# A causal attention and gated feed-forward kernel on eight cores: host-laid weights, first queries by tiles of tokens, first rotations on VectorE

## The chip, the cores and the metric

One Trainium2 chip, eight cores, two dies of four. Each core computes one of the eight batch elements by itself; nothing is exchanged. The metric is the device time of one execution in microseconds, that of the slowest core. Engines are named as in the profile: PE (TensorE, its weight loads PEld), DVE (VectorE), ACT (ScalarE), POOL (GpSimd) and SP (SyncE, which issues most DMAs).

## The reference

All in float32. x is (8, 1024, 512). Positions are counted from 0 to 1023.

```
xn = layernorm(x)                                   # no gain, no bias, eps 1e-5
q = xn @ wq -> 32 heads of 16;  k, v = xn @ wk, wv -> 8 heads of 16
q, k = rope(q), rope(k)                             # pairs (even, odd) turned by cos and sin
p = softmax(causal(q k^T / 4));  s = (p v) @ wo     # four query heads share one k, v head
g = silu(xn @ (w_ffn * scale[:, None])^T + bias)
out = x + s * g
```

## The kernel before

**Tiles and halves.** The 1024 tokens are 8 tiles of 128 (T 0 to T 7) and two halves of 512. A step is one key-value head with its four query heads and one half of the queries: 16 steps. A slot z is one step and one tile of 128 keys: 96 slots; steps 0 to 7 have four slots, 8 to 15 have eight. In each slot PE computes scores (ST, L751) of the four heads, ACT their exponentials (L1085), POOL cuts the diagonal (L1175), and PE weighs the values two slots later (PV, L765).

**Ahead of the scores of a step** stand its row maxima: A units (11 for step 0) are queries-by-keys products on PE (L717, L722), reduced by DVE (L825); POOL splits the negated maxima in three bfloat16 parts (S, L1101), PE turns them (M, L733), DVE copies them (L838) and SP writes them into q_stack (MLOAD, L564). The bfloat16 products use three parts per number, so queries and keys go from `ev` through casts on ACT (PART, L1037) and remainders on DVE or POOL (SPLIT, L508) to `parts`, to DRAM (STORE, L520) and back in another layout (KLOAD, QLOAD).

**Prologue.** LN t (L850) gives mean and variance on DVE, POOL the power (L1095), NORM t (L861) the normed tile, PE turns it (T t, L740), and ACT or DVE (DVE_T) copies it to xn_T. Projections are jobs of four chunks C: K, E and O (even and odd parts of 16 query heads, index: half, tile), V, F t (feed-forward of tile t). A chunk is one of four 128-row parts of the contraction, in four strips of 32 output rows (`strips`, L635), each of 512 columns; K 0 alone has eight chunks of 256 columns. The order on PE is written out (PROLOGUE, L121): T 0, T 1, K, with T 2 and T 3 in it, E and O of both tiles, WT 0 and 1, V, WT 2 and 3, F 0, then six chunks of F woven with A of step 0, two chunks, M 0, and four chunks woven with six A units of step 1.

**Weights.** SP loads wk, wq and w_ffn in their own layout into unused buffers (raw_k, raw_q, raw_f). ACT places wk and wq, even and odd apart, in w_qk (place_weights, L984) and scales w_ffn (SCALE, L1038); PE turns w_ffn (WT, L743) and DVE copies it to w_f (L846).

**Rotation.** ACT copies a projection from its bank to `ev` (EVAC, L1003), and DVE (tiles m = 0, K, and m = 1) or POOL (m = 2 to 5) turns it in five operations (rope_step, L485; ROPE).

**Slots.** FILL (L144 to L149) spreads the second half's T, K, E, O, V and F over slots 0 to 31. ACT_SIDE, DVE_SIDE, POOL_SIDE and SP_SIDE (L264 to L312) list by slot what each engine does beside the scores; an engine runs its list in order. SP issues every DMA in order, starting with L591; a wait of SP holds all behind it.

## Time and profile before

| what | us |
|---|---|
| median of the runs shown (356.50 and 357.78) | 357.14 |
| the profiled execution, its own time | 356.24 |
| its slowest core's span (core 3) | 354.5 |
| spans of cores 0 to 7 | 353.5, 353.7, 354.3, 354.5, 352.8, 354.1, 344.3, 341.7 |
| PE, DVE, ACT, POOL busy on core 3 | 336.8, 253.8, 210.8, 140.8 |
| ACT: one cast of 128x1024; one copy of 128x512 | 1.04; 0.6 |
| ACT: places wk, wq; scales w_ffn | 1.2, 4.0; 2.8 |
| PE: WT, 16 transposes; DVE: their copies | 2.5; 2.6 |

A span runs from the first to the last instruction of a core. A row of the timeline gives start, duration, engine, line, operation, result and operands, count, and in brackets the idle time before it with what ended it. The granted clock (PEclk) is a share of TensorE's 2.4 GHz. A group of instructions merged in one row spans them all.

### The profile page before, as it was taken

To read this page: it belongs to the slowest core of one execution; us is meant where nothing else is said; L and a number is where in the kernel's file an instruction comes from. 1 tells how busy PE (TensorE), PEld (TensorE's weight loads), DVE (VectorE), ACT (ScalarE), POOL (GpSimd) and SP (SyncE) were. 2 spreads that over 40 slices of the span, in tenths; PEclk is the share of its full clock that TensorE was granted. 3 is DMA by queue.
4 is the path that set the end of the run, shared out by engine and by line. 5 is a ranking of instruction groups with operands and counts; after the bars stand their busy time and mean duration, and the time that the engine had idled before them with its cause. 6 is when DMAs were issued, how large, how long until landed. Compare 5 with 4: busy or idle time off the path is not lost.

```text
span 354.5 us, 13844 instructions; the slowest of 8 cores (341.7 to 354.5 us)
## 1 busy us (share of the span) xinstructions
PE 336.8 (95%) x6078; PEld 186.6 (53%) x6078; DVE 253.8 (72%) x449; ACT 210.8 (59%) x452; POOL 140.8 (40%) x206
## 2 busy tenths in 40 slices
PE   5999979979899999999999999999999999999994
PEld 4423635535567788545455555555555554543440
DVE  4579746745557777688799988787999999950126
ACT  3546121444465755745458657566697979698960
POOL 2313966250788988822320312322312121212342
PEclk9998868877888888888889999999999999999999
DMA  7997692662012405231021010020000000000003
GB/s 189 281 248 132 188 185 45 177 153 50 6 48 48 94 5 154 80 92 49 2 51 48 3 49 32 33 57 25 33 5 3 4 5 4 3 3 2 2 5 118
DMA packets 15922, 24.02 MB, mean 68 GB/s; under 512 B 3774, under 2 KB 10038, under 8 KB 15670
## 3 DMA queue, kind: packets, MB, share of 16 engines
q1 hardware_dynamic: 15862, 23.14, 25.9%
q8 instruction: 48, 0.79, 1.0%
q14 instruction: 12, 0.10, 0.1%
HBM read 16.90 MB, written 6.03 MB: 65 GB/s over the span
## 4 chain that ended last, share of the span: by engine, by line
PE 74%; SPq 8%; DMA 5%; ACT 5%; issue 3%; POOL 2%; DVE 2%; DVEq 0%; ACTq 0%; POOLq 0%
PE pp L638 29%; PE st L638 18%; PE o_ps L793 16%; PE pp L717 7%; ACT probs L1085 4%; DMA k_parts<-parts 3%; SPq L611 2%; PE pp L722 2%; SPq L604 1%; DMA q_parts<-parts 1%; DVE gate L928 1%; PE pp L788 1%; SPq L600 1%; DMA q_stack<-q_parts 1%; PE o_ps L788 1%
## 5 line engine op out<-in xcount | busy, mean ns | idle before, releaser
L1085 ACT ACTIVATE probs<-st 128x512 f32<-128x512 f32 (+3 forms) x384 | 169.1, 495 | 89.0 <-PE st L638 87.1
L825 DVE TENSOR_REDUCE mp<-pp 128x1 f32<-128x512 f32 (+3 forms) x297 | 181.6, 653 | 46.7 <-PE pp L722 33.0
L638 PE MATMUL st<-q_stack,k_stack 99*32 99x512 bf16 (+3 forms) x1536 | 140.6, 338 | 1.7 <-ACT probs L1085 1.6
L1175 POOL TENSOR_SCALAR_AFFINE_SELECT probs<-probs 128x512 f32<-128x512 f32 x64 | 40.6, 635 | 115.0 <-ACT probs L1085 114.9
L638 PEld LDWEIGHTS st<-q_stack,k_stack 99*32 99x32 bf16 x1536 | 58.7, 100 | 44.4 <-ACT probs L1085 26.0
L793 PE MATMUL o_ps<-probs,v_ones 128*32 128x512 f32 (+3 forms) x704 | 79.1, 506 | 0.0
L717 PE MATMUL pp<-k_stack,q_stack 96*32 96x352 bf16 (+9 forms) x916 | 72.6, 293 | 0.0
L722 PE MATMUL pp<-k_stack,q_stack 128*32 128x128 bf16 (+1 forms) x976 | 55.1, 208 | 0.0
L638 PE MATMUL pp<-k_stack,q_stack 96*32 96x512 bf16 x512 | 54.1, 391 | 0.1
L717 PEld LDWEIGHTS pp<-k_stack,q_stack 96*32 96x32 bf16 x916 | 37.4, 101 | 27.5 <-issue 13.8
L638 PE MATMUL pp<-xn_T,w_qk 128*32 128x512 f32 (+1 forms) x352 | 48.8, 657 | 0.7 <-ACT xn_T L1046 0.7
L722 PEld LDWEIGHTS pp<-k_stack,q_stack 128*32 128x32 bf16 x976 | 37.3, 102 | 20.5 <-issue 16.7
L638 PE MATMUL pp<-w_f,xn_T 128*32 128x512 f32 x256 | 41.2, 712 | 0.0
L638 PE MATMUL pp<-w_o,a_T 128*32 128x512 f32 x256 | 33.3, 593 | 0.2 <-DVE gate L928 0.2
L793 PEld LDWEIGHTS o_ps<-probs,v_ones 128*32 128x32 f32 x704 | 26.2, 114 | 5.1
L638 PEld LDWEIGHTS pp<-k_stack,q_stack 96*32 96x32 bf16 x512 | 17.0, 97 | 17.5 <-DVE mp L825 7.8
L638 PEld LDWEIGHTS pp<-xn_T,w_qk 128*32 128x32 f32 x352 | 13.0, 124 | 13.9 <-issue 12.1
L463 POOL TENSOR_TENSOR a_pair<-xn,r_sum 128x256 f32<-128x256 f32 x15 | 9.3, 620 | 24.9 <-DVE r_sum L889 24.9
L1037 ACT CAST parts<-ev 128x1024 bf16<-128x1024 f32 (+1 forms) x12 | 12.5, 1042 | 9.0 <-POOL ev L505 5.2
L882 DVE STREAM_TRANSPOSE xn<-o_sb 128x512 f32<-128x512 f32 (+1 forms) x17 | 11.4, 671 | 4.8 <-ACT o_sb L1059 4.7
L928 DVE SCALAR_TENSOR_TENSOR y_f<-pp,gate 128x512 f32<-128x512 f32 x3 | 2.1, 692 | 17.6 <-PE pp L638 17.6
L1098 POOL TENSOR_TENSOR rstd<-mean_var,minus_half 128x1 f32<-128x1 f32 x8 | 5.4, 677 | 22.6 <-DVE mean_var L859 22.6
(81 smaller groups left out, 279.5 us busy)
## 6 DMA issues: line engine op xcount, KB each, us to landing
q_stack<-q_parts SPq DMA_DIRECT2D x16, 192.0 KB, 3.7
q_parts<-parts SPq DMA_DIRECT2D x3, 768.0 KB, 5.2
x_t<-x SPq DMA_DIRECT2D x8, 256.0 KB, 8.8
q_stack<-q_parts SPq DMA_DIRECT2D x16, 128.0 KB, 3.6
out<-x_t SPq DMA_DIRECT2D x8, 256.0 KB, 2.1
probs<-L_attn_wq SPq DMA_DIRECT2D x1, 1024.0 KB, 10.2
cos_sin<-rope_q SPq DMA_DIRECT2D x2, 512.0 KB, 9.5
probs<-L_ffn_weight SPq DMA_DIRECT2D x1, 1024.0 KB, 14.0
```

The source lines that it names most:

```text
L463: queue.tensor_tensor(blocks(a_pair[:, pair % 2, :], cols)[:, :, side * HD:(side + 1) * HD], blocks(o_t[:, n % 2, :], cols)[:, :, 0:HD], r ...
L611: sp.dma_start(w_o[(2 * h + s) * HD:(2 * h + s + 1) * HD, :, :], wo_rows[s, h]).then_inc(wo_loaded, 16)
L638: mm = nc.tensor.matmul(to[j:j + 32, :], stationary[:, j:j + 32], moving, start=start, stop=stop)
L717: nc.tensor.matmul(to[j:j + STRIP, 0:own], q_stack[0:DATA_ROWS, n % QBUF, one], k_stack[0:DATA_ROWS, first // HALF, g, 0:own], start=True, ...
L722: mm = nc.tensor.matmul(to[j:j + STRIP, own:width], q_stack[:, n % QBUF, one], k_stack[:, first // HALF, g, None, own:own + STRIP].to_broa ...
L788: mm = nc.tensor.matmul(sums_of(g)[32 * h:32 * h + 32, a:b], v_ones[:, kt, s % KV, :], probs[:, z % PBUF, h, a - first:b - first], start=( ...
L793: mm = nc.tensor.matmul(o_ps[32 * h:32 * h + 32, first:first + n], v_ones[:, kt, s % KV, :], probs[:, z % PBUF, h, 0:n], start=(kt == 0), ...
L825: nc.vector.tensor_reduce(mp[:, n % 2, h:h + heads, column], got[:, 0:heads * width].rearrange("p (h k) -> p h k", h=heads), AX.X, ALU.max ...
L882: nc.vector.transpose(o_t[:, n % 2, cols], o_sb[:, n % 2, cols]).then_inc(o_turned, 1)
L1037: nc.scalar.copy(parts[rows, n % 2, part, :, :], ev[rows, n % 2, :, :]).then_inc(part_copied[n], 1)
L1085: nc.scalar.activation(probs[:, z % PBUF, h, 0:n], st[:, unit % ST_BANKS, 0:n], ACT.Exp).then_inc(exp_done, 1)
L1175: nc.gpsimd.affine_select(out=probs[:, z % PBUF, :, 0:P], in_=probs[:, z % PBUF, :, 0:P], pattern=[[0, R], [1, P]], compare_op=ALU.is_ge, ...
```

## The change

- **Weights.** The host lays out wq and wk in five tiles (even and odd apart), wo by rows and w_ffn transposed. The copies on ACT, WT on PE and their copies on DVE are gone. w_ffn's scale is now multiplied in by DVE (SCALE, four operations of 128x512) with a scale row spread over partitions. A chunk now takes every fourth feature (T reads `xn[:, n % 2, c::NC]`), which is how each weight's rows are read contiguously. wk's table has its own buffer, and the host puts the factor 1/4 in the queries' table.
- **First queries.** E and O of the first tile come ahead of K, by tiles of tokens: chunk c is tile c of the tokens, four matmuls of the whole array with 128 columns each. E, O, V and F 0 of the first half use the whole array instead of four strips (WHOLE_TILE). K is computed with its two halves of tokens in the two halves of the partitions, so its later operations are 128x256 instead of 64x512.
- **First rotations.** DVE turns tiles 1, 0 and 4 straight from the banks, in six operations (rope_banks, TURN); EVAC of them on ACT is gone. Tiles 2, 3 and 5 stay as they were.
- **Queues.** ACT issues STORE 1 (three parts) and QLOAD 0 itself; SP the rest. The load order is x 0 to 3, tile 0, w_v, tile 1, x 4, x 5, table, K's tile, its table, x 6, x 7, tiles 2 and 3, w_f, scale. Bias and w_o come later. KFIRST loads the keys of two heads first, and the other six follow.
- **Order.** Six chunks of F, not four, stand ahead of A 0, and two, not four, behind M 0. In the slots S s is put first in POOL's list, G 3 goes from slot 1 to 2, KLOAD 1, TABLE and WO are placed by slot. Warm matmuls: 38 ahead of T 0 (30 before), and nine ahead of E 0's first chunk.

```diff
-WARM = 30
+WARM = {("T", 0): 38, ("C", ("E", 0, 0), 0): 9}
-DVE_T = (2, 3)
+DVE_T = (2,)
-A0_CHUNKS, M0_AT = 6, 8
+F_AHEAD, A0_CHUNKS, M0_AT = 6, 12, 14
+BY_TILE = [("E", 0, 0), ("O", 0, 0)]
+_e, _o = (projection([job]) for job in BY_TILE)
+PROLOGUE = ([("T", 0), _e[0], ("T", 1), _o[0], ("T", 2), _e[1], ("T", 3), _o[1], _e[2], _o[2], _e[3], _o[3]]
+            + projection([("K", 0), ("E", 0, 1), ("O", 0, 1)]) + _v
+            + _f[:F_AHEAD] + woven(_f[F_AHEAD:A0_CHUNKS], a_units(0)) + _f[A0_CHUNKS:M0_AT] + [("M", 0)]
+            + woven(_f[M0_AT:], a_units(1)[:EARLY_A]))
+WHOLE_TILE = [("E", 0, 0), ("O", 0, 0), ("E", 0, 1), ("O", 0, 1), ("V", 0), ("F", 0)]
+TURNS = (1, 0, 4)
...
-POOL_SIDE[1].append(("G", HT - 1))
+POOL_SIDE[2].append(("G", HT - 1))
...
-    POOL_SIDE[A_END[s]].append(("S", s))
+    POOL_SIDE[A_END[s]].insert(0, ("S", s))
...
+SP_SIDE[3] += [("TABLE", 0), ("QEDGE", QBUF - 1), ("QLOAD", QBUF - 1)]
+for c in range(NC):
+    SP_SIDE[W_FIRST - 15 + 2 * c].append(("WO", c))
+SP_SIDE[STORE_SLOT[3] + 3].append(("KLOAD", 1))
...
+        def rope_banks(eng, m, step):
...
+            if step == 0:
...
+                wait_made(eng, job)
+                times(ev[:, b, 0, cols], got, table[:, 0, :]).then_inc(roped[m], 1)
+            elif step == 1:
+                times(turn[:, 0, 0, cols], got, table[:, 1, :]).then_inc(dve_read if i else roped[m], 1)
+            elif step == 2:
+                wait_made(eng, job)
+                times(turn[:, 0, 1, cols], got, table[:, 0, :]).then_inc(roped[m], 1)
+            elif step == 3:
+                times(ev[:, b, 1, cols], got, table[:, 1, :]).then_inc(dve_read, 1)
...
+            def whole(to, stationary, moving, start, stop):
+
+                return nc.tensor.matmul(to, stationary, moving, start=start, stop=stop)
...
+                    if job in BY_TILE:
+                        for i in range(NC):
+                            mm = whole(pp[:, bank, c * P:(c + 1) * P], w_qk[:, tile, i, :],
+                                       xn_T[:, i, c * P:(c + 1) * P], i == 0, i == NC - 1)
...
-            side(("LN", 0))
-            for t in range(1, HT):
-                side(("LN", t, 0))
-                side(("NORM", t - 1))
-                side(("LN", t, 1))
-            side(("NORM", HT - 1))
-            run([("T", 2), ("T", 3)], [])
...
+            for name in [("LN", 0), ("LN", 1), ("NORM", 0), ("LN", 2), ("NORM", 1), ("LN", 3), ("NORM", 2), ("NORM", 3)]:
                 side(name)
-            run([("WT", 0), ("WT", 1)], [])
-            side(("LN", 7))
-            run([("WT", 2), ("WT", 3)], [])
+            run([("T", 2)], [("LN", HT), ("LN", HT + 1)])
+            for m in (1, 0):
+                for step in range(6):
+                    rope_banks(dve, m, step)
+            for name in ([("SPLIT", 1, 0), ("SPLIT", 0, 0), ("SPLIT", 0, 1), ("SPLIT", 1, 1)]
+                         + [("SCALE", c) for c in range(NC)] + [("LN", t) for t in range(HT + 2, NT)]):
+                side(name)
...
+            for name in [("T", 0), ("T", 1), ("T", 3), ("PART", 1, 0), ("STORE", 1, 0), ("PART", 0, 0), ("PART", 0, 1),
+                         ("PART", 1, 1), ("STORE", 1, 1), ("QLOAD", 0, (0,)), ("EVAC", ("E", 0, 1)), ("STORE", 1, 2),
+                         ("EVAC", ("O", 0, 1)), ("QLOAD", 0, (1, 2)), ("EVAC", ("V", 0)), ("TANH", 0),
+                         ("PART", 2, 0), ("TANH", 1), ("PART", 2, 1), ("TANH", 2)]:
...
+            for name in ([("KEDGE", 0), ("QEDGE", 0), ("STORE", 0, 0), ("STORE", 0, 1), ("STORE", 0, 2), ("KFIRST", 0, (2,)),
+                          ("KFIRST", 0, (1,)), ("KFIRST", 0, (0,)), ("BIAS", 0), ("QEDGE", 1), ("QLOAD", 1), ("KEDGE", 1),
+                          ("KLOAD", 0), ("QEDGE", 2), ("QLOAD", 2), ("MLOAD", 0), ("QEDGE", 3), ("QLOAD", 3),
+                          ("STORE", 2), ("TABLE", 1), ("QEDGE", 4), ("QLOAD", 4)]):
                 side(name)
```

## Rows read from the trace of the kernel before

**Rows 1.** The view of the cores: span and mean granted clock.

```profile
core 3: 354.5 us, clock 0.910
core 7: 341.7 us, clock 0.990
```

**Rows 2.** Windows, core 3: length, busy time (instructions) by engine, PEclk, DMA share, GB/s.

```profile
48.00:50.00 2.00, 2.00 (x21) 0.77 (x17) 1.10 (x3) 0.94 (x2) 0.00 (x0) 0.50 1.14 212
...
100.00:120.00 20.00, 20.00 (x432) 14.49 (x425) 13.05 (x24) 12.47 (x28) 17.65 (x23) 0.81 0.33 79
...
140.00:180.00 40.00, 40.00 (x674) 20.61 (x670) 31.00 (x56) 21.92 (x52) 16.14 (x26) 0.81 0.22 56
```

**Rows 3.** Windows of core 7, the engines in the order PE, PEld, DVE, ACT, POOL.

```profile
100.00:120.00 20.00, 18.47 (x460) 11.72 (x451) 15.18 (x28) 13.88 (x30) 18.32 (x24) 1.00 0.33 68
...
140.00:160.00 20.00, 19.66 (x378) 11.24 (x374) 18.69 (x34) 12.84 (x32) 7.19 (x14) 1.00 0.25 74
```

**Rows 4.** Waits of PE, core 3, 66 to 80 and 80 to 100 us.

```profile
PE pp L733 <- POOL m_parts L1115: 1.8, 1, 1.8
...
PE pp L733 <- POOL m_parts L1115: 1.4, 1, 1.4
```

**Rows 5.** Timeline of core 3, prologue.

```profile
2.10 3.12 PEld L803 LDWEIGHTS o_ps<-ident 128*128 128x128 bf16 x30 [2.10 <-POOL ident L1151]
2.10 3.38 PE L803 MATMUL o_ps<-ident 128*128 128x128 bf16 x30 [2.10 <-POOL ident L1151]
...
5.06 0.69 DVE L854 BATCH_NORM_STATS2 stats<-x_t 128x6 f32<-128x512 f32 x1 [0.17 <-DMA x_t<-x]
...
5.67 0.53 DVE L866 TENSOR_SCALAR xn<-x_t,mean_var,rstd 128x512 f32<-128x512 f32 x1
...
6.25 1.12 PE L740 MATMUL pp<-ident,xn 128*128 128x128 f32 x4 [0.77 <-DVE xn L866]
...
7.66 0.69 DVE L854 BATCH_NORM_STATS2 stats<-x_t 128x6 f32<-128x512 f32 x1 [1.18 <-DMA x_t<-x]
...
47.19 0.23 PE L717 MATMUL st<-k_stack,q_stack 96*32 96x32 bf16 x3 [2.20 <-DMA q_stack<-q_parts]
```

**Rows 6.** Timeline of PE: core 0's first A unit, first scores of cores 0, 3.

```profile
47.20 0.23 PE L717 MATMUL st<-k_stack,q_stack 96*32 96x32 bf16 x3 [2.08 <-DMA q_stack<-q_parts]
...
64.51 0.43 PE L638 MATMUL st<-q_stack,k_stack 99*32 99x512 bf16 x1
...
65.74 0.43 PE L638 MATMUL st<-q_stack,k_stack 99*32 99x512 bf16 x1
```

**Rows 7.** Timeline of PE: V on core 7, WT and F 0 on core 3.

```profile
34.02 3.70 PE L638 MATMUL pp<-w_v,xn_T 128*32 128x128 f32 x128
...
33.85 1.25 PE L747 MATMUL pp<-ident,probs 128*128 128x128 f32 x8
...
40.58 4.41 PE L638 MATMUL pp<-w_f,xn_T 128*32 128x512 f32 x32
```

**Rows 8.** Groups of DVE by shape, core 3, 0 to 66 us.

```profile
L513 DVE TENSOR_TENSOR ev<-ev,parts 128x1024 f32<-128x1024 f32 x1 | 1.2, 1241 | 0.1
...
L493 DVE TENSOR_TENSOR turn<-ev,cos_sin 128x512 f32<-128x512 f32 x1 | 0.7, 693 | 0.0
```

**Rows 9.** The chain that ended last, core 3, 25 to 47 us: start, duration, what.

```profile
25.40 7.83 DMA k_parts<-parts
...
40.60 3.87 DMA q_parts<-parts
44.49 2.45 DMA q_stack<-q_parts
```

**Rows 10.** A window of core 2.

```profile
14.00:16.00 2.00, 2.00 (x16) 0.92 (x12) 2.00 (x2) 0.98 (x2) 1.58 (x1) 0.50 1.04 340
```

**Rows 11.** Timeline of POOL, core 3: the first half of G 3.

```profile
73.90 1.27 POOL L1131 TENSOR_TENSOR gate<-gate,y_f 128x512 f32<-128x512 f32 x1
```

More of the change, by code:

```diff
@@ L208 @@
 ORDER = PROLOGUE + [o for ops in SLOTS for o in ops] + TAIL
[L212 removed]
+SA_AT = {o: n for n, o in enumerate(o for o in ORDER if o[0] in ("T", "A", "M") and o not in ACT_T)}
 TURNED = {o: n for n, o in enumerate(ACT_T)}
@@ L270 @@
 IN_PARTS = (0, 1)
+TURNS = (1, 0, 4)
 for m in (3, 4, 5):
-    for job in TILE_JOBS[m]:
-        ACT_SIDE[JOB_END[job] + 1].append(("EVAC", job))
     r = JOB_END[TILE_JOBS[m][-1]] + 1
-    POOL_SIDE[r] += [("ROPE", m, 0)]
-    POOL_SIDE[r + 1] += [("ROPE", m, 1)]
-    POOL_SIDE[r + 2] += [("ROPE", m, 2)]
-    ACT_SIDE[r + 3] += [("PART", m, 0)]
-    POOL_SIDE[r + 3] += [("SPLIT", m, 0)]
-    ACT_SIDE[r + 4] += [("PART", m, 1)]
-    POOL_SIDE[r + 4] += [("SPLIT", m, 1)]
-    STORE_SLOT[m] = r + 6
-    SP_SIDE[r + 6] += [("STORE", m)] + ([("KLOAD", 1)] if m == 3 else [])
+    if m in TURNS:
+        for odd, job in enumerate(TILE_JOBS[m]):
+            DVE_SIDE[JOB_END[job] + 1] += [("TURN", m, step) for step in ((0, 1), (2, 3, 4, 5))[odd]]
+        slots = (r + 1, r + 2, r + 3, r + 4)
+    else:
+        for job in TILE_JOBS[m]:
+            ACT_SIDE[JOB_END[job] + 1].append(("EVAC", job))
+        for step in range(3):
+            POOL_SIDE[r + step].append(("ROPE", m, step))
+        slots = (r + 4, r + 4, r + 6, r + 6)
+    for part in range(2):
+        ACT_SIDE[slots[2 * part]].append(("PART", m, part))
+        POOL_SIDE[slots[2 * part + 1]].append(("SPLIT", m, part))
+    STORE_SLOT[m] = slots[3] + 1
+    SP_SIDE[STORE_SLOT[m]].append(("STORE", m))
 ACT_SIDE[0] += [op for op in ACT_T if op[1] >= HT] + [("TANH", HT - 1)]
-POOL_SIDE[1].append(("G", HT - 1))
+POOL_SIDE[2].append(("G", HT - 1))
 ACT_SIDE[JOB_END["V", 1] + 1].append(("EVAC", ("V", 1)))
@@ L659, in chunk @@
                 if kind == "F":
-                    pe.wait_ge(sa_free, SA_AT["WT", c] + 1)
-                    mm = strips(pp[:, bank, :], xn_T[:, c, k % HT * P:(k % HT + 1) * P], w_f[:, c, :], start, stop)
+                    pe.wait_ge(wf_scaled, c + 1)
+                    mm = times(pp[:, bank, :], xn_T[:, c, k % HT * P:(k % HT + 1) * P], w_f[:, c, :], start, stop)
                 elif kind == "V":
@@ L800, in _ @@
             for op in ORDER:
-                for _ in range(WARM if op == ("T", 0) else 0):
+                for _ in range(WARM.get(op, 0)):
                     nc.tensor.matmul(o_ps[:, 0:P], ident16[:, :], ident16[:, :], start=True, stop=True)
@@ L963, in _ @@
                 first = [("NORM", 6), ("NORM", 7)] if z == 0 else []
-                run(SLOTS[z], sorted(first + DVE_SIDE[z], key=lambda n: n[0] not in ("Y", "W", "WP")))
+                run(SLOTS[z], sorted(first + DVE_SIDE[z], key=lambda n: n[0] not in ("Y", "W", "WP", "TURN")))
             for name in DVE_SIDE[NZ]:
@@ L974, in _ @@
                 side(("WF", t))
+            for t in range(HT, NT):
                 if t not in POOL_FINAL:
```

444 lines of the change are left out of this document (229 added, 215 removed).

## The prediction

> **What bounds the kernel now.** I read the view of the cores first. The time is that of the slowest core, and six of eight cores span 352.8 to 354.5 us (the table of the profile) and core 3 has a mean granted clock of 0.91, while core 7 ends 12.8 us before it at 0.99 [rows 1]. The windows of core 3 say where: in the two windows of 100 to 120 and 140 to 180 us the granted clock is 0.81, between the levels of 1.2 and 2.4 GHz, and PE is busy all 60 us of them [rows 2]. Core 7, at 1.00, has PE at 18.5 of 20 and POOL at 18.3 in one of these windows and DVE at 18.7 in another [rows 3]: there other engines nearly bind. So on the cores that set the time TensorE is the bound in the slots (one slot is one step of 128 keys), and what moves the start of slot 0 moves the end.
>
> Then the waits of PE on core 3. Ahead of A 0 it is 2.2 us, for q_stack [rows 5]; between 66 and 80 one of 1.8 us and between 80 and 100 one of 1.4 us, both for POOL's m_parts (the maxima of steps 1 and 2) [rows 4]. Last the timeline of the prologue: T 0 begins at 6.25, A 0 at 47.19, slot 0 (its first scores) at 65.74 on core 3 and at 64.51 on core 0 [rows 5, 6]. From slot 0 to the end it is 354.5 - 65.7 = 288.8 us on core 3 and, with core 0's span of 353.5, 289.0 there.
>
> **The prologue, rebuilt.** Ahead of T 0 NORM 0 is moved behind LN 1: x 1 lands at 5.06 and its three operations take 0.69 + 0.18 + 0.15, with gaps until 6.2, and NORM 0 itself 0.53, so T 0 starts at about 6.8, not 6.25 (0.5 lost) [rows 5]. The 38 warm matmuls by the row of 30 in 3.38 take 4.3 us from 2.10, until 6.4: hidden in that wait. x 2 was behind wk and landed at 7.66; x 0 and x 1 are 1.28 apart, so it and x 3 now come near 6.4 and 7.7, tile 0 of the weights near 8.9 and tile 1, behind w_v, near 11.3. T 0 and its copy on ScalarE (0.57) end at 8.5, and the nine warm matmuls (1.0 us) between T 0 and E 0's first chunk lie under the wait for tile 0; if tile 0 came sooner they would cost up to 1.0.
>
> A chunk by tokens is four matmuls of 128 columns. The nearest rows: V's 16 such groups took 3.70 at clock 1.00, 0.23 each, and eight 128-wide transposes 1.25 at clock 0.81, 0.16 each [rows 5, 7]. That gives 0.92 a chunk at least; if each of the two halves of a float32 matmul showed its weight load (transposes at 0.155) it would be twice that. I take 1.0, by V. PE: T 0 6.8 to 7.9, E 9.0 to 10.0, T 1 to 11.1, then from 11.3 ten pieces more: T 2 and T 3 at 1.1 and seven chunks at 1.0, end at 20.5. Before, K's last chunk was done near 18.5 and T plus K were all of it; E and O are now done 5 us earlier than at their old end of 25.4. K behind them costs what it did, eight steps of 0.43: 24.0. E and O of the second tile, eight chunks at 1.05 (32 records of w_f in 4.41 are four chunks at clock 0.81 [rows 7]), end at 32.3; V at 4.4, 36.7; six chunks of F, 6.3: 43.0. The four WT (16 transposes, 2.5 us of PE, and 2.6 of DVE copies) are gone from this path [rows 7]. ScalarE loses six weight copies (1.2 + 4.0) and four scalings (2.8), which were hidden, and costs nothing now. So PE reaches A 0 at 43.0 instead of 45.0.
>
> Are the keys and queries there by then? DVE turns E and O from the bank, six operations at 0.69 [rows 8] from 19.5: 23.8. K follows with six of 256 columns. No row has that shape; between 0.15 (one column) and 0.69, nearer the upper, I take 0.42: 26.3. SPLITs are 1.24 for 1,024 columns [rows 8] and 0.69 for K's 512; with ScalarE's casts (1.04, 0.6) between them: SPLIT 1,0 to 27.6, 0,0 to 28.3, 0,1 to 29.6, 1,1 to 31.2. The last key store goes out at 30.3 and lands in 3.9 by the row of a queries' store (the 7.83 of before is that of two stores issued behind w_o); KFIRST needs as long again as a load of queries, 2.45 to 3.7: 38. ScalarE's queue issues STORE 1,2 at 31.4 and lands it at 35.9 by the row of 3.87; QLOAD 0's last two issue then, 1.8 us at most, and land in 2.45 to 3.7: 39 to 41 [rows 9]. Its own waits hold EVAC O 0,1 and EVAC V; both are ready to run by 33 and 37 and nothing needs them sooner. Their DMA issues, six at 0.6 to 1.8 us, take the place of the removed copies. A 0 then waits for PE, not for data: 43.0 against 47.2, and 1 to 2 us of slack is all the cover; without it, each us of the chain costs one.
> If the second queue moves no byte sooner, nothing changes in this sum, since the transfers are hidden behind PE: the Trainium skill ("DMA: Bandwidth & Descriptors", section "Issuing engines are not separate DMA queues") says that a second issuing engine saves only sequencer time. By that rule ScalarE's stores share the engines with w_f.
>
> From A 0 to slot 0 core 0 took 17.3 us and core 3 18.5, its clock at 0.50 from 48 to 50, after the wait for q_stack [rows 2, 6]. Four chunks of F stood ahead of A 0 and now six do, so two (2.1 us) leave this stretch: 15.2. Slot 0 at 58.2, that is 7.5 earlier on core 3. Against this stands the cold start: core 2 had 0.50 from 14 to 16 us [rows 10], which before was hidden by the wait for q_stack, and now lies on PE's path. Four chunks at half clock cost 3 to 4; on the slowest of eight I allow 1.0. **Prologue: 6.5 gained.**
>
> **The slots.** POOL's S 1 ran behind G 3 (two operations of 1.27 [rows 11]) and S 2 behind two of ROPE 3 of the same length. In both slots S is now put first (G 3 a slot later). Both waits of PE, 1.8 and 1.4, are shorter than what is moved away, so they go: 3.2, of which I count 2.8, as MLOAD 1 now stands behind STORE 2 and QLOAD 4 in SP's queue. TURN 4 puts six operations of 0.69 on DVE, 4.1 us, where core 3 has it at 13.05 of 20 [rows 2], and takes POOL's ROPE 4 away: covered; on a core at full clock near 140 us it would cost up to 4.1. WO, TABLE and KLOAD 1 are later but 10 slots or more ahead of their use, hidden.
>
> **Sum.** 354.5 - 6.5 - 2.8 = 345.2 span; 1.7 lie around the span (356.2 to 354.5): 346.9. The median shown is 0.9 over that execution: 347.8, and I say 347.5, 2.7% below 357.14. The measurement can tell about 2%, 350.0 and 364.3 being the lines.
>
> **Rivals.** (a) The new chain stalls or the clock falls: PE waits for weight tiles at 9 to 12 us, or for QLOAD 0, whose waits stand in ScalarE's own order. For: only 1 to 2 us of slack, and a wait of 2.2 was followed by 0.50. Against: the load of the DMA engines is less than before. 3 to 6 us of the gain go: 350 to 354. Chance 0.20.
> (b) The earlier start does not reach the end, because DVE or POOL bind in slots 8 to 31, as on core 7 [rows 3]; then only the wait of 3.2 and little else is kept, 352 to 356. Against: core 3's DVE is at 31.0 of 40 and its PE never idle. Chance 0.12.
> (c) More cores keep the clock at 1.00. Core 7 ended 12.8 sooner, so the slowest could come near 335 to 341. Six of eight were at 0.81 and their matmuls stay as dense. Chance 0.08.
> (d) Slower or level: strips become whole-array matmuls in E, O, V and F 0, and their weight loads show. By 0.155 less what full clock gives, some 0.125 for each of two halves: 32 by-token matmuls, 16 of V and 12 of 512 columns, 60 x 0.25 = 15 us of which half lies at 0.81, more than the 9.3 gained: 356.2 - 9.3 + 15 = 362. It decides against the change from 0.15 us a matmul upward. Against: 30 full-array warm matmuls took 0.113 each while the same number of loads were busy 3.12 us of the same 3.38 [rows 5], so loads run under matmuls. Chance 0.05.
> The Trainium skill ("TensorE: Matmul & The Clock Gate", section "The mechanism") has it that loads overlap running matmuls only when their row group differs; by that rule (d) would hold, and the row of warm matmuls contradicts it.
>
> My forecast has 0.55, 344 to 350. Faster by over 2%: 0.50 of it, 0.08 of (c) and 0.08 of (a), 0.66. Slower: 0.03, the upper end of (d). Within 2%: 0.31. The range 341 to 356 leaves out (c), most of (d) and a rest of (b), under 0.2.
>
> **What would show it.** Slot 0's first scores at 58 to 60 us; A 0 at 43 with no wait for q_stack over 1 us; E and O by tokens in 8 us, not 15; no wait of PE for m_parts between slots 0 and 10; from slot 0 to the end 286 us. A wait at A 0 proves (a), the same 289 behind slot 0 or more proves (b), a clock of 1.00 on core 3 proves (c), PEld not overlapping PE in V proves (d).

## The result and the profile after

The changed kernel takes 329.72 us (median of 11, 328.45 to 332.22) against 358.4 for the kernel before in the same comparison (median of 10, 356.5 to 359.49): ratio 0.918 [0.914, 0.9221]. The prediction was 347.5, with a range from 341 to 356.

The view of the cores of the changed kernel, four of its eight (span, mean granted clock):

```profile
core 0: 325.4 us, clock 1.000
...
core 3: 324.6 us, clock 0.992
...
core 5: 322.2 us, clock 1.000
core 6: 327.7 us, clock 0.994
```

No core has a mean near 0.90 any more. In the kernel before six of eight had 0.90 to 0.91, core 3 of [rows 1] among them. The profiled execution took 329.53. Windows of core 6, columns as in [rows 2]:

```profile
48.00:50.00 2.00, 1.82 (x50) 0.93 (x54) 1.48 (x3) 0.63 (x1) 1.92 (x3) 1.00 0.51 116
100.00:120.00 20.00, 17.71 (x511) 14.04 (x507) 14.00 (x26) 10.68 (x27) 14.35 (x20) 0.91 0.46 104
140.00:180.00 40.00, 39.28 (x789) 19.99 (x782) 37.62 (x70) 26.80 (x64) 10.52 (x22) 1.00 0.13 37
```

Against [rows 2]: the granted clock is 1.00 in the first and the last window, where it was 0.50 and 0.81, and 0.91 in the middle one, where it was 0.81. In the 40 us from 140 PE does 789 matmuls, not 674, DVE is now busy for 37.6 of the 40, and POOL has 10.5, not 16.1. The 0.91 has a cause in the trace, a stall of PE for which the profile names no releaser, and a stretch at 0.50 behind it:

```profile
115.19 0.22 PE L825 MATMUL pp<-k_stack,q_stack 128*32 128x96 bf16 x3 [2.29 <-issue]
```

```profile
116.00:118.00 2.00, 2.00 (x52) 1.97 (x48) 1.69 (x4) 1.25 (x3) 0.90 (x2) 0.50 0.26 74
```

All eight cores have this stall, at the same line between 110 and 116 us and 1.3 to 2.3 us long. On core 6, the slowest, it is longest. The timeline of PE on core 6, T 0 to the first scores, which answers to [rows 5] and [rows 6]:

```profile
6.13 0.68 PE L843 MATMUL pp<-ident,xn 128*128 128x128 f32 x4
...
8.54 1.13 PE L720 MATMUL pp<-xn_T,w_qk 128*128 128x128 f32 x8 [1.23 <-DMA w_qk<-wqk]
...
13.70 4.63 PE L720 MATMUL pp<-xn_T,w_qk 128*128 128x128 f32 x40
18.26 3.66 PE L761 MATMUL pp<-xn_T,w_qk 128*32 128x256 f32 x64
21.85 7.13 PE L720 MATMUL pp<-xn_T,w_qk 128*128 128x512 f32 x16
28.82 3.73 PE L720 MATMUL pp<-w_v,xn_T 128*128 128x128 f32 x32
32.40 3.60 PE L720 MATMUL pp<-w_f,xn_T 128*128 128x512 f32 x8
...
37.67 0.22 PE L825 MATMUL st<-k_stack,q_stack 128*32 128x128 bf16 x1
...
52.64 0.40 PE L715 MATMUL st<-q_stack,k_stack 99*32 99x512 bf16 x4 [0.69 <-DMA q_stack<-m_rows]
```

A 0 starts at 37.67 without a wait, 9.5 us before its start on core 3 in [rows 5], and slot 0 at 52.64, 13.1 before. Its waits for weights and POOL, over the whole span (total, times, longest):

```profile
PE pp L720 <- DMA w_qk<-wqk: 1.2, 1, 1.2
...
PE pp L836 <- POOL m_parts L1183: 0.7, 1, 0.7
```

So the span of 354.5 (core 3) became 327.7 (core 6), 26.8 less: 13.1 ahead of slot 0, and 13.7 behind it (288.8 before, 275.1 now). The second number is larger than anything that the change was expected to do in the slots (2.8).

**How the clock mixes into the number.** On other chips the kernel before ran in some executions with every core near the full clock (means of about 0.97 or more), and then took 345 to 349 us; where two or more cores fell to a mean of 0.90, it took 356 to 364, and once 384.8. Executions with a core below 0.925, per chip:

| chip | kernel before | changed kernel |
|---|---|---|
| chip of the result | all 10 at 356.5 or more; the profiled one has six cores at 0.90 | 0 of 11 above 332.3 |
| first chip of the experiments (e) | 0 of 5, but means of 0.93 to 0.99 | not run; four variants (e1 to e4) likewise, see there |
| second (f) | 4 of 7 | 0 of 4 |
| third (g) | 9 of 9 | 0 of 5 |
| fourth (h) | 1 of 7 | 0 of 4 |
| fifth (i) | 7 of 7 | not run |

With all cores near the full clock on both sides the ratio is 0.9525 [0.9436, 0.9614] on the second chip and 0.9478 [0.943, 0.9526] on the fourth: **about 17 us of the gain are the change's own, and some 11 are the clock that no longer falls.** The 11 are 288.8 on core 3 against 277.5 from slot 0 to the end, the mean of eight cores of the kernel before at near the full clock (f2, below). The trace of before held that level too: core 7, at 0.99, takes 276.8 from slot 0 (64.93) to its end (341.7).

### The profile page after: what moved, and what is told of

Its sections match the earlier page's. It is cut to its first block, busy times and chain, and to the rows that moved or that the text cites. A ratio compares the mean times of both kernels' runs of the same rounds, so it can differ in the third digit from the quotient of the medians.

```text
span 327.7 us, 13576 instructions; the slowest of 8 cores (322.2 to 327.7 us)
## 1 busy us (share of the span) xinstructions
PE 310.2 (95%) x5943; PEld 180.2 (55%) x5943; DVE 251.1 (77%) x457; ACT 197.2 (60%) x436; POOL 127.0 (39%) x200
## 3 DMA queue, kind: packets, MB, share of 16 engines
HBM read 17.16 MB, written 6.03 MB: 71 GB/s over the span
## 4 chain that ended last, share of the span: by engine, by line
PE 74%; DVE 8%; DMA 6%; ACT 5%; issue 4%; SPq 2%; POOL 0%; DVEq 0%; ACTq 0%
PE pp L715 24%; PE st L715 18%; PE o_ps L888 16%; PE pp L820 7%; DVE mp L920 4%; ACT probs L1153 4%; PE pp L720 2%; PE pp L761 2%; DMA bias_bc<-bias 2%; DMA w_qk<-wqk 2%; PE pp L825 1%; DMA k_parts<-parts 1%; PE pp L843 1%; DMA q_stack<-m_rows 1%; PE pp L883 1%
## 5 line engine op out<-in xcount | busy, mean ns | idle before, releaser
L715 PE MATMUL st<-q_stack,k_stack 99*32 99x512 bf16 (+3 forms) x1536 | 133.9, 327 | 1.9 <-ACT probs L1153 1.1
L888 PE MATMUL o_ps<-probs,v_ones 128*32 128x512 f32 (+3 forms) x704 | 75.7, 484 | 1.7 <-issue 1.7
L820 PE MATMUL pp<-k_stack,q_stack 96*32 96x352 bf16 (+11 forms) x916 | 66.9, 277 | 0.8 <-DVE mp L920 0.5
L825 PE MATMUL pp<-k_stack,q_stack 128*32 128x128 bf16 (+2 forms) x976 | 51.8, 201 | 2.3 <-issue 2.3
L820 PEld LDWEIGHTS pp<-k_stack,q_stack 96*32 96x32 bf16 x916 | 33.1, 97 | 25.5 <-issue 9.7
L825 PEld LDWEIGHTS pp<-k_stack,q_stack 128*32 128x32 bf16 x976 | 32.7, 97 | 19.3 <-issue 15.7
L715 PE MATMUL pp<-w_f,xn_T 128*32 128x512 f32 x224 | 29.5, 593 | 0.1
L715 PEld LDWEIGHTS pp<-k_stack,q_stack 96*32 96x32 bf16 x512 | 16.5, 95 | 17.7 <-DVE mp L920 7.9
L715 PE MATMUL pp<-xn_T,w_qk 128*32 128x512 f32 x128 | 17.6, 592 | 0.0
L720 PE MATMUL pp<-xn_T,w_qk 128*128 128x128 f32 (+1 forms) x80 | 15.1, 342 | 2.0 <-DMA w_qk<-wqk 1.2
L720 PEld LDWEIGHTS pp<-xn_T,w_qk 128*128 128x128 f32 x80 | 10.4, 192 | 6.0 <-issue 5.1
```

The lines of the kernel that those rows point to most:

```text
L715: mm = nc.tensor.matmul(to[j:j + 32, :], stationary[:, j:j + 32], moving, start=start, stop=stop)
L720: return nc.tensor.matmul(to, stationary, moving, start=start, stop=stop)
L820: nc.tensor.matmul(to[j:j + STRIP, 0:own], q_stack[0:DATA_ROWS, n % QBUF, one], k_stack[0:DATA_ROWS, first // HALF, g, 0:own], start=True, ...
L825: mm = nc.tensor.matmul(to[j:j + STRIP, own:width], q_stack[:, n % QBUF, one], k_stack[:, first // HALF, g, None, own:own + STRIP].to_broa ...
L888: mm = nc.tensor.matmul(o_ps[32 * h:32 * h + 32, first:first + n], v_ones[:, kt, s % KV, :], probs[:, z % PBUF, h, 0:n], start=(kt == 0), ...
```

## The experiments

Means over eight cores, from the profiled execution of each (A 0 and slot 0: their starts; i2: its four cores at the higher clock), for the kernels that are compared by them:

| | A 0 | slot 0 | slot 0 to end | span |
|---|---|---|---|---|
| f2 before | 48.1 | 64.8 | 277.5 | 342.3 |
| h1 before, w_o late | 44.6 | 60.3 | 277.1 | 337.4 |
| i1 before, w_ffn by host | 50.0 | 66.2 | 277.3 | 343.5 |
| i2 before, three parts | 47.4 | 62.5 | 279.1 | 341.6 |
| f1, h2 changed | 37.6, 38.0 | 52.6, 52.3 | 273.7, 272.4 | 326.3, 324.7 |
| f3 changed, strips | 44.1 | 59.6 | 271.8 | 331.4 |
| g3 changed, K first | 40.7 | 57.2 | 271.5 | 328.7 |
| f4 changed, whole array in the slots too | 37.8 | 53.4 | 279.6 | 333.0 |
| h3 changed, old list of POOL | 37.8 | 52.7 | 273.7 | 326.4 |
| h4 changed, one queue | 37.8 | 52.6 | 272.8 | 325.4 |

### First chip: four variants (e1 to e4)

On this chip every kernel had mean clocks of 0.93 to 0.99 on all cores; the kernel before took 349.4 (348.2 to 350.1). The unmodified changed kernel wasn't among the four, so they stand against each other only, and at clocks that differ from core to core; f3, h3 and h4 repeat three of them beside it.

e1, strips in place of the whole array:

```diff
-WHOLE_TILE = [("E", 0, 0), ("O", 0, 0), ("E", 0, 1), ("O", 0, 1), ("V", 0), ("F", 0)]
+WHOLE_TILE = []
...
-                            mm = whole(pp[:, bank, c * P:(c + 1) * P], w_qk[:, tile, i, :],
+                            mm = times(pp[:, bank, c * P:(c + 1) * P], w_qk[:, tile, i, :],
```

> The changed kernel, with E, O, V and F 0 of the first half again in four strips of 32 columns, all else as changed. Theory A (the strips in a long dense row bring the clock down to 0.81, and it stays there until the projections end): cores show 0.81 from some 20 us on, the time rises by 10 to 14 us to 340 to 344. Theory B (the clock stays up for another reason, such as less DMA traffic or the removed copies, and strips cost the same as the whole array): clock 1.00 on all cores, 329 to 331 us.

Measured: 342.3 (341.0 to 343.3). That lies in theory A's range, but e3 and e4, which keep the whole array, are at 341 and 339: the lower clock here isn't the strips'.

e2, the kernel before with the whole array in the same jobs:

```diff
+WHOLE_TILE = [("E", 0, 0), ("O", 0, 0), ("E", 0, 1), ("O", 0, 1), ("V", 0), ("F", 0)]
...
+                times = whole if job in WHOLE_TILE else strips
...
-                    mm = strips(pp[:, bank, tokens], w_qk[:, c % NC, tile, :], xn_T[:, c % NC, tokens], start, stop)
+                    mm = times(pp[:, bank, tokens], w_qk[:, c % NC, tile, :], xn_T[:, c % NC, tokens], start, stop)
```

> The kernel before with one edit: E, O, V and F 0 of the first half as one whole-array matmul instead of four strips. Theory A: the clock stays at 1.00 past 30 us on most or all cores, time 342 to 347 us. Theory B: six or more cores at 0.81 as before, 357 to 360 us.

Measured: 347.5 (347.4 to 347.8), 1.8 under the kernel before, with means of 0.94 to 0.98: neither theory, as the kernel before didn't fall to 0.90 here either.

e3, POOL's list as before:

```diff
-POOL_SIDE[2].append(("G", HT - 1))
+POOL_SIDE[1].append(("G", HT - 1))
...
-    POOL_SIDE[A_END[s]].insert(0, ("S", s))
+    POOL_SIDE[A_END[s]].append(("S", s))
```

> The changed kernel with POOL's order of before in the slots: S behind ROPE and others in its slot, G 3 in slot 1. By the prediction's step the two waits of PE for the maxima, 3.2 us, come back: 332 to 333 us. The rival, that POOL has slack now, gives 329 to 330.

Measured: 340.8 (339.4 to 343.2). Both ranges were for a full clock; h3 answers the question.

e4, STORE 1 and QLOAD 0 taken out of ACT's list and put in SP's, between STORE 0 and KFIRST:

```diff
-                         ("PART", 1, 1), ("STORE", 1, 1), ("QLOAD", 0, (0,)), ("EVAC", ("E", 0, 1)), ("STORE", 1, 2),
+                         ("PART", 1, 1), ("EVAC", ("E", 0, 1)),
...
+                           ("KFIRST", 0, (2,)), ("KFIRST", 0, (1,)), ("QLOAD", 0, (0,)), ("KFIRST", 0, (0,)), ("QLOAD", 0, (1, 2)),
```

> The changed kernel with every transfer of the first queries issued by SP, woven with the keys' by time, none by ACT. If the transfers are hidden behind PE as predicted, 329 to 331 us and A 0 at most 1 us later. If the first A unit hangs on them, it starts 3 to 5 us later and the time is 332 to 335.

Measured: 339.2 (338.3 to 340.2), the lowest of the four. Strips are the dearest of the changed kernel's variants, 3.1 over it. On the fourth chip the same kernel (h4) takes 328.8. Here all eight cores of its profile have 0.81 to 0.86 from 20 to 40 us; core 4:

```profile
20.00:40.00 20.00, 20.00 (x108) 10.85 (x100) 14.93 (x25) 4.89 (x7) 7.39 (x5) 0.81 0.55 137
```

So a changed kernel can lose its clock as well, and where it does, 10.2 us are left between it and the kernel before (349.4).

### Second chip: the clock, and the whole array (f1 to f4)

f1 is the changed kernel, unmodified.

> The changed kernel as it is, as the reference of its chip, beside the kernel before. If the clock depends on the chip and not on the kernel, this chip shows windows of 0.81 in both, and the ratio to before is 0.97, as in the four runs of the first group (0.970 to 0.995). If the change itself keeps the clock up, all cores show 1.00 and the ratio is 0.92.

Measured: 329.8 (329.0 to 331.3), all cores at 0.99 or more in all four executions. The ratio, 0.9525 at near the full clock, is neither of the two expected: in the other executions the kernel before was lower.

f2 is the kernel before, unmodified, as a kernel of its own.

> The kernel before as it is, for a profile on this chip. If the chip decides, its clock is between 0.95 and 1.00 and its time 345 to 350; if it is the kernel, 0.81 from 25 to 180 us and 356 to 360.

Measured: the profiled execution took 347.15 with cores at 0.975 to 0.995, three others 362.6 to 363.2 with four cores each at 0.89 to 0.91: both expected cases, on one chip. The profiled one shows what the kernel before is without the fallen clock. Two of its cores:

```profile
core 3: 340.2 us, clock 0.985
...
core 6: 345.4 us, clock 0.985
```

Core 6, timeline of PE, A 0 and the first scores:

```profile
51.02 0.27 PE L717 MATMUL st<-k_stack,q_stack 96*32 96x32 bf16 x3 [7.24 <-DMA q_stack<-q_parts]
...
67.78 0.38 PE L638 MATMUL st<-q_stack,k_stack 99*32 99x512 bf16 x1
```

Its window of 100 to 120 us, and its waits for POOL from 66 us to the end:

```profile
100.00:120.00 20.00, 19.08 (x492) 13.04 (x484) 15.50 (x29) 13.04 (x27) 19.08 (x24) 1.00 0.38 84
```

```profile
PE pp L733 <- POOL m_parts L1115: 4.9, 3, 2.4
```

At full clock PE is done sooner with its own work, and its waits for others grow: 7.2 us for q_stack where [rows 5] had 2.2 (2.9 to 7.2 on the eight cores), and 4.9 us for m_parts where [rows 4] had 1.8 and 1.4. A 0 itself comes no sooner, at 48.1 in the mean against 47.9 over the eight cores of the profile before. What was half hidden under a slow PE is what the change removes.

f3 is e1's kernel beside f1.

> The changed kernel with strips in E, O, V and F 0 of the first half, now beside the unchanged one on the same chip. Strips bring the clock down: 8 to 14 us above f1. Strips cost nothing: within 1 us of f1.

Measured: 335.2, 335.9 and 338.0, and one execution at 363.3 with four cores at 0.86 and 0.93. The first three are 6.1 over f1 (335.9 to 329.8), between the two expectations. Core 0 has a mean clock of 1.000 in f3 and 0.996 in f1; its PE in the prologue of f3, and then the row of the queue that brings instructions, up to 60 us (packets, MB, share of 16 engines):

```profile
13.85 1.94 PE L715 MATMUL pp<-xn_T,w_qk 128*32 128x128 f32 x59
18.27 2.93 PE L715 MATMUL pp<-xn_T,w_qk 128*32 128x128 f32 x99 [2.48 <-issue]
...
25.37 2.14 PE L761 MATMUL pp<-xn_T,w_qk 128*32 128x256 f32 x35 [2.54 <-issue]
...
34.01 3.75 PE L715 MATMUL pp<-w_v,xn_T 128*32 128x128 f32 x119
```

```profile
q8 instruction: 7, 0.11, 0.8%
```

and the same of f1:

```profile
29.35 3.73 PE L720 MATMUL pp<-w_v,xn_T 128*128 128x128 f32 x32
```

```profile
q8 instruction: 5, 0.08, 0.6%
```

V takes 3.75 for 119 of its 128 strips (all 128 took 3.70 in [rows 7]) and 3.73 in 32 whole matmuls: the matmuls themselves cost the same. On core 0 the loss is in two stalls of 2.5 us in which PE waits for nothing that the profile shows, one among the strips of E and O, where PE has four times the instructions, and one in K behind them, whose strips are the same in f1; the queue that brings instructions moves seven packets on every core, where f1 has four or five. That PE ran out of instructions is my reading of these two facts, not shown by itself. The Trainium skill ("Advanced Engine Details and Errata", section "ISA Cache") states a cache line of 16 KB; 0.11 MB in seven packets is such a size, and nothing more of it shows here.

The other seven cores have 1.9 to 3.9 us of such stalls in the prologue, and A 0 comes 6.5 later in the mean. On five of them the clock adds its part: behind the stall in K the window of 26 to 30 us is at 0.50 to 0.57, where f1 has 1.00 on all eight cores, and 35 strips of K take 3.24 us on core 4 against 2.14 on core 0. How much of the 6.1 each of the two makes isn't separated.

f4, the whole array for every E, O, V and F, in the slots too:

```diff
-WHOLE_TILE = [("E", 0, 0), ("O", 0, 0), ("E", 0, 1), ("O", 0, 1), ("V", 0), ("F", 0)]
+WHOLE_TILE = [(k, hf, i) for k in "EO" for hf in range(2) for i in range(2)] + [("V", 0), ("V", 1)] + [("F", t) for t in range(NT)]
```

> The changed kernel with the whole array also in E, O, V and F of the second half, in the slots. If strips draw the clock down, the slots gain where the clock was under 1.00: 2 to 6 us under f1. If weight loads of 128 columns show between other matmuls, 30 chunks and 16 groups cost 0.1 to 0.25 each, 3 to 8 us more. Neither: within 1 us.

Measured: 335.8 to 336.5, and one at 388.2 with one die at 0.81 to 0.84. At a clock of 1.00 it is 6.6 slower than f1. By the means 5.9 lie behind slot 0 (279.6 against 273.7) and 0.8 ahead of it, where F 1 to F 3 are whole here too. So the whole array pays where projections follow each other and costs between the small matmuls of the slots; the changed kernel has it just so. What makes it dearer there isn't shown.

### Third chip: order and rotations (g1 to g4)

g1 is again the changed kernel.

> The changed kernel as it is, the reference of this group. On a chip whose cores keep 1.00 in it, 329 to 331 us; on one with windows of 0.81 in every kernel, 337 to 340.

Measured: 330.2 (328.2 to 332.4); the kernel before had pairs of cores at 0.90 in nine of nine executions.

g2 is e2's kernel.

> The kernel before with E, O, V and F 0 of the first half on the whole array. Theory A (the dense row of strips is what brings long stretches of 0.81 in the kernel before): its disturbed executions go and its time is that of the kernel before's undisturbed ones, 345 to 348. Theory B (whole or strips makes no difference to the clock): it has the same mixture as the kernel before, some executions 10 to 15 us longer. Whatever the clock, its queries are ready no sooner, so it stays at least 12 us over g1.

Measured: 344.4, 344.4, 346.5 and 348.4 with the cores at 0.97 or more, and 355.9, 356.8 and 383.4 with pairs lower. The median of the first four, 345.5, lies 1 to 1.5 us under the kernel before at such clocks on the other chips, and e2 was 1.8 under it on its own; across chips that is hardly clear of the noise. The clock falls in three of seven executions instead of nine of nine: a mixture, as theory B has it, but a lighter one than that of the kernel before beside it.

g3, K first again, with its weights and the order of rotations; E and O of the first tile by 512 columns behind it, and the nine warm matmuls ahead of E 0 gone with the tiles of tokens:

```diff
-PROLOGUE = ([("T", 0), _e[0], ("T", 1), _o[0], ("T", 2), _e[1], ("T", 3), _o[1], _e[2], _o[2], _e[3], _o[3]]
-            + projection([("K", 0), ("E", 0, 1), ("O", 0, 1)]) + _v
+PROLOGUE = ([("T", 0), ("T", 1), ("T", 2), ("T", 3)]
+            + projection([("K", 0), ("E", 0, 0), ("O", 0, 0), ("E", 0, 1), ("O", 0, 1)]) + _v
...
-TURNS = (1, 0, 4)
+TURNS = (0, 1, 4)
```

> The changed kernel with K first, then E and O by 512 columns behind it, none by tiles of tokens, and DVE turning K first. By the prediction E and O were done 5 us sooner by the new order, which only counts where the first A unit waits for the queries: A 0 then waits 3 to 5 us and the time rises by that, 333 to 335 on a full clock. If PE was the bound at A 0 anyway with slack to spare: within 1 us of g1.

Measured: 333.1 (332.7 to 336.1), 2.9 over g1. A 0 is 3 us later than in f1 and h2 and slot 0 nearly 5. The number is the expected one, the way isn't: no core waits for the queries at A 0. PE itself is late. Core 6, K on PE and the window of its first part:

```profile
13.15 5.03 PE L760 MATMUL pp<-xn_T,w_qk 128*32 128x256 f32 x64 [0.72 <-ACT xn_T L1114]
```

```profile
12.00:16.00 4.00, 3.28 (x31) 1.63 (x33) 2.24 (x7) 0.58 (x1) 1.09 (x2) 0.50 1.00 318
```

On seven of eight cores these 64 strips take 5.0 to 6.1 us at 0.50, where the changed kernel needs 3.66 at 1.00 (core 6, above). Ahead of them PE waits 2.1 to 2.8 us for normed tiles, in gaps that the changed kernel fills with chunks of E and O and the nine warm matmuls. So what the new order buys at A 0 is in large part PE's clock and filled gaps, not earlier queries; the order and the warm matmuls were not separated.

g4, ACT copies E 0, O 0 and K 0 from their banks again and DVE rotates them from `ev` in five operations:

```diff
-                for step in range(6):
-                    rope_banks(dve, m, step)
+                for step in range(3):
+                    rope_step(dve, nc.vector, m, step, 0)
```

> The changed kernel with tiles 1 and 0 turned as before: ScalarE copies E, O and K from the banks, DVE turns them in five operations. The copies add one of 0.6 us behind O, and the 1024-wide product replaces two of 0.69: the chain is 0.6 us longer or the same. Rotation from the banks matters little: within 1 us of g1. If it matters for DVE or banks: 2 us or more.

Measured: 330.0 (329.8 to 331.4): nothing in the time. But four of eight cores now wait 0.45 to 1.08 us for k_stack at A 0 (core 0: 0.68, A 0 at 38.56) and a fifth 0.62 for q_stack, where none does in g1, and slot 0 comes 1.5 later in the mean (53.8 against 52.3). The rotations only have to end before PE does; from the banks they do, and with the copies they just miss it.

### Fourth chip: loads, S and the second queue (h1 to h4)

h1, the kernel before with w_o's loads issued by slot:

```diff
-            for s in range(2):
-                for h in range(R):
-                    sp.dma_start(w_o[(2 * h + s) * HD:(2 * h + s + 1) * HD, :, :], wo_rows[s, h]).then_inc(wo_loaded, 16)
...
             for z in range(NZ):
+                if 0 <= z - (W_FIRST - 15) < 2 * R:
+                    s, h = divmod(z - (W_FIRST - 15), R)
+                    sp.dma_start(w_o[(2 * h + s) * HD:(2 * h + s + 1) * HD, :, :], wo_rows[s, h]).then_inc(wo_loaded, 16)
```

> The kernel before with one edit: w_o's eight transfers are issued in the slots instead of ahead of the first ones. Theory A (the fall of the clock from about 25 us on comes of what the prologue loads beside PE's float32 work, 1 MB of w_o above all): clock 1.00 on all cores, 344 to 348 us. Rival B (it comes of PE's own float32 work in strips, beside which the copies and weight placements run; w_o is nothing): as the kernel before in the same share of executions, 355 to 360 us with pairs of cores at 0.90 where the chip does it at all. At full clock both expect the time of the kernel before at full clock, 345 to 348, within 1 us.

Measured: 342.3 (341.1 to 343.4) beside 346.6 for the kernel before, 4.3 less; ratio 0.988 [0.9817, 0.9943]. Neither theory had this: at full clock both expected nothing. On the clock it decides nothing, as it fell in only one of seven executions of the kernel before here. Core 3 up to 48 us: SP's issue of w_o in f2, the row of the transfers with the keys' stores (count, KB each, median us to landing) in f2, and that row in h1:

```profile
16.81 7.98 SPq L611 DMA_DIRECT2D w_o<-L_attn_wo  x8
```

```profile
k_parts<-parts SPq DMA_DIRECT2D x3, 128.0 KB, 6.0
```

```profile
k_parts<-parts SPq DMA_DIRECT2D x3, 128.0 KB, 3.3
```

The loads of w_o, first needed in the slots, keep the first keys' stores on their way for 6.0 us instead of 3.3, and for 4.5 to 8.4 instead of 2.6 to 3.3 over the eight cores; the chain from these stores to q_stack is what A 0 waits for. The landing is the larger part, not SP's 7.98 us of issuing: in h1 the first key store goes out only 1.4 us earlier in the mean of the cores, and on core 3 later, at 26.4 against 25.8. In the mean A 0 comes 3.5 and slot 0 4.5 earlier without the loads, though not on every core: on core 3 A 0 stays (46.7 and 46.6), as DVE and ACT are then the chain until the last store goes out at 38.2. The 7.83 us of [rows 9] fits the same reading.

h2 is the changed kernel.

> The changed kernel, for a reference on this chip: 329 to 331 us, clock 0.99 to 1.00 on all cores in all executions, first scores of slot 0 at 51 to 53.5 us.

Measured: 328.6 (328.3 to 329.5).

h3 is e3's kernel.

> The changed kernel with POOL's list in the old order: S behind the stores' operations in its slot, G 3 in slot 1. My prediction gave the slots' order of S 2.8 us. It was priced from waits of PE for m_parts on a core at the lower clock. Theory A (the price holds): 332 to 333.5 us, and PE's waits for m_parts grow from 0.7 to about 3.5 us. Rival B (the order is worth little at full clock): within 1 us of the changed kernel beside it, 329.5 to 331.

Measured: 329.05, 329.08 and 331.1, and one at 372.1 with two pairs of cores at 0.90 and 0.83. From slot 0 to the end it needs 1.3 us more than h2 in the mean of the cores (and as much as f1); the median of the three is 0.5 over h2, and they are not clear of each other: theory B. PE's waits for POOL, core 0, 50 to 120 us:

```profile
PE pp L836 <- POOL m_parts L1183: 1.6, 2, 1.3
```

The eight cores have 0.7 to 2.8 there, in h2 there is none, and the kernel before has 4.9 (f2). Even with the old list most of that wait is gone; what else shortens it, the rotation of tile 4 moved from POOL to DVE most likely, was not tried.

h4 is e4's kernel.

> The changed kernel with STORE 1 and QLOAD 0 issued by SP between its other transfers, none by ACT. Theory A (queue of issue doesn't matter, since A 0 starts straight behind PE's own work at 37.7 us and QLOAD 0 lands earlier): within 0.7 us, 329.5 to 331. Rival B (SP's waits for STORE 0's parts hold QLOAD 0 until after A 0's turn): A 0 at 39 to 41 us and 332 to 334 us.

Measured: 328.8 (328.2 to 329.8): theory A, the second queue is worth nothing.

### Fifth chip: do the simple parts add up (i1, i2)

i1, the kernel before with w_ffn from the host and no WT:

```diff
-            + [("WT", 0), ("WT", 1)] + projection([("V", 0)]) + [("WT", 2), ("WT", 3)] + projection([("F", 0)])
+            + projection([("V", 0)]) + projection([("F", 0)])
...
-            run([("WT", 0), ("WT", 1)], [])
+            dve.wait_ge(wf_loaded, 32)
+            for n in range(NC):
+                nc.vector.tensor_tensor(w_f[:, n, :], w_f[:, n, :], scale_bc[:, :], ALU.mult).then_inc(wf_scaled, 1)
```

> The kernel before with w_ffn transposed by the host and loaded straight into w_f, the scale multiplied in by DVE as four operations; the 16 transposes WT (two groups, 1.06 and 1.09 us for 8 each in the rows beside, 2.2 us of PE in all, 3 to 4 with the waits around them) and their copies are gone, the order of PE is otherwise the old one. Theory A (ahead of A 0 the kernel before is bound by QLOAD 0: it waits 2 to 7 us for q_stack there): what WT gives up goes into that wait, which grows to 5 to 9 us, and the time is within 1.5 us of the kernel before beside it. Rival B (PE's own work is the bound in the prologue): 3 to 5 us faster.

Measured: 358.5 (median of 6) beside 358.0 for the kernel before, pairs of cores low in both; the one execution without them took 348.6. Theory A's time, but not its way: the wait for q_stack doesn't grow. Core 2: DVE's four scalings, then PE's F 0 and A 0:

```profile
38.62 7.87 DVE L955 TENSOR_TENSOR w_f<-w_f,scale_bc 128x512 f32<-128x512 f32 x4
...
40.51 1.07 PE L638 MATMUL pp<-w_f,xn_T 128*32 128x512 f32 x8 [2.78 <-DVE w_f L955]
...
53.12 0.27 PE L717 MATMUL st<-k_stack,q_stack 96*32 96x32 bf16 x3 [4.62 <-DMA q_stack<-q_parts]
```

PE now waits for the scalings (2.8 and twice less), and then for q_stack all the same, 1.2 to 4.6 us on the eight cores where f2 had 2.9 to 7.2. A 0 comes 1.9 later than in f2.

i2, i1 with late w_o (h1) and the whole array (e2):

> The kernel before with three parts together: w_ffn by the host as in i1, w_o's loads in the slots as in h1, E, O, V and F 0 with the whole array as in e2 and g2. The old order (K first), the weights of Q and K placed by ACT, the old rotations, the old list of POOL stay. Theory A (parts add up, and late w_o brings QLOAD 0 early enough that the others show): 345 to 347 less 4.2 less 2.3 less some 2 to 4 of WT, 335.5 to 338.5 us; A 0 at 39 to 42 us. Rival B (QLOAD 0 stays the bound as long as K goes first and ACT places the weights): A 0 stays at 42 to 46 us, and the time at 340 to 343 us.

Measured: 346.0 in one execution, 355.6 to 356.0 in three. Cores of the profiled one, and a window of core 0:

```profile
core 0: 353.5 us, clock 0.901
core 1: 353.7 us, clock 0.897
core 2: 342.7 us, clock 0.965
core 3: 339.8 us, clock 0.979
```

```profile
100.00:120.00 20.00, 20.00 (x436) 14.68 (x428) 13.30 (x24) 12.34 (x27) 17.70 (x24) 0.81 0.35 80
```

Three parts that are each in the change are worth little here together: the one execution without a fallen pair is at 346.0, where the kernel before takes 345 to 349 on other chips. A 0 stays at 45.7 to 50. No core waits for q_stack any more; PE waits 2.4 to 4.1 us for the scalings (7.85 us for four on every core), which were built into the old order at the place of WT, and 2.0 to 6.2 for normed tiles. Theory A fails, and rival B too: its ranges, 42 to 46 and 340 to 343, lie below what was measured, and its reason, QLOAD 0, is gone. How much K's place would still hold back isn't shown by this run.

## Why the prediction was wrong

**The clock** is the step that failed most. The prediction held the slowest core at 0.81 ("Six of eight were at 0.81 and their matmuls stay as dense") and gave the other case, rival (c), 0.08, with 335 to 341. It was the case, worth 11.3 us (288.8 to 277.5 behind slot 0). The time ended 5 below (c)'s range too: 335 is the forecast less core 7's lead (347.5 - 12.8 = 334.7), so it has only the 6.5 of the prologue in it, and at full clock the prologue gave 12.5. That two of eight cores of the same execution had 0.97 and 0.99 with the same matmuls (cores 6 and 7, the latter in [rows 1]) was the sign that the low clock isn't a property of the code alone, and it was given too small a chance.

What keeps the clock up is **open**. No part by itself brings the fall back: f3, without the whole array, fell in one of four executions, and f4, with more of it, too; g3 (K first) and g4 (the old rotations) in none of five where the kernel before fell in 9 of 9. h3 differs by POOL's list alone and fell in one of four. Counted together, variants of the changed kernel on the second to fourth chip fell in 3 of 26 executions, itself in 0 of 13 there, the kernel before in 14 of 23 (f2's own four left out), the kernel before with one to three parts in 11 of 21. That i1 and i2 still fall (8 of 10, on a chip where the kernel before fell in 7 of 7) says that w_ffn's layout, late w_o and the whole array do not keep it up by themselves. That g2 fell less often than the kernel before beside it leaves room for a part of the whole array's. Q's and K's weights laid out by the host, and most of the order of the loads, are in every variant that rarely falls and were not taken out. They don't suffice everywhere either: e4 has them and was at 0.81 to 0.86 early on, on a chip where the changed kernel itself was not run.

**Prologue, 6.5 gained.** At full clock it is 12.5 by the means (64.8 to 52.3), 13.1 on the slowest cores of the two profiles. Its parts in the prediction's order:
- T 0 at 6.8: it came at 6.13 on core 6, as before. 0.7 too much.
- A chunk by tokens 1.0: five of them in 4.63, 0.93. E and O done at 20.5: at 18.3. The wait for tile 0 was 1.2.
- K, E and O of the second tile, V, six F, 22.5 us by rows at 0.81 and 1.00 mixed: 19.4 at 1.00. With the lines above this makes 37.7 for 43.0; 3.1 of the 5.3 lie here, and most of that is again the clock.
- K's operations of 256 columns 0.42: 0.41 to 0.43.

```profile
22.09 0.42 DVE L542 TENSOR_TENSOR ev<-pp,cos_sin_k 128x256 f32<-128x256 f32 x1 [0.54 <-PE pp L761]
...
29.01 3.56 DVE L963 TENSOR_TENSOR w_f<-w_f,scale_bc 128x512 f32<-128x512 f32 x4
...
34.52 3.31 DVE L958 TENSOR_SCALAR xn<-x_t,mean_var,rstd 128x512 f32<-128x512 f32 x2
```

- A 0 waits for PE, not for data: right (core 6 above, DVE's rows of it just here).
- A 0 to slot 0 in 15.2: 15.0. A cold start of 1.0: none on the slowest core. Cores 3 and 4 have one: after a wait of 1.5 and 1.7 us for tile 0 they are at 0.50 from 10 to 12 us, and their A 0 is at 38.8.
- What it was measured against was off as well. At full clock the kernel before isn't earlier than 47.2, it is at 48.1 in the mean, since stores and loads, not PE, set it, and the trace of before had core 7 waiting 6.03 us for q_stack at 0.99. w_o's loads beside these stores cost 4.3 us (h1), and the prediction had called that edit "hidden". The price was there to be read, 7.83 us for stores where another took 3.87 [rows 9]; the prediction even named w_o beside the 7.83, used it only to time the new chain, and counted no gain for it.

**Slots, 2.8 gained.** At full clock 277.5 became 272.4 and 273.7: 3.8 to 5.1. The mechanism holds (waits for m_parts 4.9 to 0.7 or none), the size was read from a PE at 0.81, where two waits are 3.2 [rows 4]. S first in POOL's list is the smaller part: it takes 0.7 to 2.8 us of waits away (h3), of which the time shows 0.5.

**Rival (a)**, stalls for weights or QLOAD 0: 1.2 (1.5 and 1.7 with a cold start behind them on cores 3 and 4) and nothing. **(b)** is excluded: slot 0 to the end shrank. **(d)** is excluded by f1 and f3: V whole is as fast as V in strips. On core 6 above V's 32 records of 128 columns take 3.73 and F's 8 records of 512 columns 3.60: four times the weight loads for the same number of columns add 0.13. The rule that loads overlap only in another row group (the Trainium skill, "TensorE: Matmul & The Clock Gate", section "The mechanism") is contradicted by these rows. In the prologue strips are in fact the dearer form (f3).

So at full clock the change is worth 17 us, and the runs give its parts, each with the others in place: whole array in the prologue 6.1 (f3), E and O first by tokens with their warm matmuls 2.9 (g3), S first about 0.5, not clear of the noise (h3), the second queue and the rotations from banks nothing (h4, g4). Late w_o and the weights laid out by the host were not taken out of it. No variant beat the changed kernel by more than 0.2 us. Added to the kernel before alone: late w_o 4.3 (h1), whole array 1 to 2 (e2, g2), w_ffn by the host nothing (i1). The two lists don't add to 17 and need not: each part is worth what the next limit lets through, as i2 shows.

## What to carry to other kernels

A load that is needed late still costs early if it shares the queue and the engines with a chain of small stores and loads that something waits for: compare the landing time of equal transfers before calling it hidden. Read each wait at the clock at which the kernel after will run; under a slow TensorE the others' lateness is half covered, and a faster one shows it. Work that fills PE's gaps is worth the clock behind the gaps too (g3). Where cores of one execution differ in their granted clock, give both levels a real chance, and price every term at both.
